# x transposed by VectorE in 32x32 blocks instead of by TensorE, and last layers in equal chunks of four groups, in a recommendation tower on one core

**Profiler page.** How to read it: one execution, slowest core, us unless ns; L and a number is a source line. 1 busy time by engine, 2 the same in 40 slices (tenths; PEclk the granted TensorE clock), 3 DMA queues, 4 the chain that set the end, 5 groups by cost and what they waited for, 6 DMA issues and landing times.

```text
span 488.6 us, 7324 instructions
## 1 busy us (share of the span) xinstructions
PE 417.2 (85%) x2432; PEld 224.8 (46%) x2432; DVE 290.3 (59%) x454; ACT 288.4 (59%) x925; POOL 312.6 (64%) x324
## 2 busy tenths in 40 slices
PE   0006689799999999997788999999999999999977
PEld 0001244346554655542333665554435556575466
DVE  3415776767665776657776776666766676567000
ACT  1002257666777666774667566668866654666752
POOL 4777777777777777777777777777777777000000
PEclk9999688989999999998899999999999999999989
DMA  8575777888787778788888887888888988880000
GB/s 236 112 215 158 225 206 239 225 243 242 215 238 219 260 194 267 204 244 235 202 239 252 247 231 230 221 246 226 230 238 225 258 231 217 221 238 27 1 1 0
DMA packets 43932, 99.66 MB, mean 204 GB/s; under 512 B 9803, under 2 KB 21973, under 8 KB 43766
## 3 DMA queue, kind: packets, MB, share of 16 engines
q1 hardware_dynamic: 32002, 90.37, 61.9%
q0 software_dynamic: 10240, 5.26, 8.0%
q10 hardware_dynamic: 1652, 3.56, 2.7%
HBM read 90.76 MB, written 8.39 MB: 203 GB/s over the span
## 4 chain that ended last, share of the span: by engine, by line
POOL 54%; PE 21%; issue 17%; DMA 4%; ACT 3%; SPq 1%; DVE 0%
POOL gath L172 54%; PE bank_C L351 8%; PE bank_H L351 8%; PE bank_G L351 3%; DMA xh<-xs_d 2%; DMA gath<-in_table,ids_sb 1%; ACT gq L247 1%; PE bank_T L358 1%; DMA base_sb<-in_base 1%; ACT pq L247 1%; ACT xblk L247 0%; PE bank_X L366 0%; ACT top L247 0%; SPq L194 0%; ACT hx L247 0%
## 5 line engine op out<-in xcount | busy, mean ns | idle before, releaser
L172 POOL DMA_INDIRECT gath<-in_table,ids_sb x320 | 312.4, 976 | 102.4 <-issue 97.2
L224 DVE TENSOR_TENSOR z<-op 117x512 f32<-117x512 f32 x448 | 280.1, 696 | 151.3 <-DMA op<-xs_d 115.1
L351 PE MATMUL bank_H<-z,w1s 117*64 117x512 f32 x896 | 226.4, 630 | 45.1 <-DVE z L224 44.9
L351 PEld LDWEIGHTS bank_H<-z,w1s 117*64 117x64 f32 x896 | 56.9, 140 | 143.8 <-issue 103.3
L351 PEld LDWEIGHTS bank_G<-xblk,hx 128*103 128x103 f32 x512 | 70.2, 174 | 55.2 <-issue 39.1
L351 PE MATMUL bank_G<-xblk,hx 128*103 128x156 f32 x512 | 86.6, 314 | 1.0 <-ACT hx L247 0.7
L247 ACT ACTIVATE gq<-bank_G 39x156 f32<-39x156 f32 (+5 forms) x288 | 80.3, 279 | 3.3
L247 ACT ACTIVATE xblk<-bank_X 32x156 f32<-32x156 f32 x256 | 74.3, 290 | 2.2
L247 ACT ACTIVATE pq<-bank_G 64x240 f32<-64x240 f32 (+1 forms) x192 | 64.5, 336 | 14.8 <-PE bank_G L351 10.9
L247 ACT ACTIVATE hx<-bank_T 128x512 f32<-128x512 f32 x32 | 19.3, 603 | 80.0 <-PE bank_T L358 77.7
L247 ACT ACTIVATE hx<-bank_X 128x156 f32<-128x156 f32 x64 | 19.2, 300 | 45.0 <-PE bank_X L366 44.5
(11 more groups left out here) (19 smaller groups left out, 74.5 us busy)
## 6 DMA issues: line engine op xcount, KB each, us to landing
op<-xs_d SPq DMA_DIRECT2D x160, 468.0 KB
gath<-in_table,ids_sb POOLq DMA_INDIRECT x320
xh<-xs_d SPq DMA_DIRECT2D x32, 156.0 KB
xs_d<-gath SPq DMA_DIRECT2D x32, 140.0 KB
xs_d<-gath SPq DMA_DIRECT2D x32, 100.0 KB
w2f<-in_w ACTq DMA_DIRECT2D x1, 1280.0 KB, 9.4
wt_sb<-in_wt ACTq DMA_DIRECT2D x1, 512.0 KB
xs_d<-gath SPq DMA_DIRECT2D x32, 15.0 KB
```

What stands on the lines that cost most here:

```text
L172: pool.indirect_dma_start(out=gath[:, k % NG, j, :], out_offset=None, in_=table, in_offset=bass.IndirectOffsetOnAxis(ap=ids_sb[:, k, j:j + ...
L224: nc.vector.tensor_tensor(z[:, n, cols], op[:, k % NO, a, cols], op[:, k % NO, b, cols], ALU.mult).then_inc(s_z, 1)
L351: return nc.tensor.matmul(dst, lhsT, rhs, start=first, stop=last)
```

**Timings so far.**

- time, median of 3 runs: 490.37 us
- profiled execution, own time: 490.46 us
- its span: 488.6 us
- TensorE matmul busy: 417.2 us (85%)
- VectorE busy: 290.3 us (59%)
- ScalarE busy: 288.4 us (59%)
- GpSimd busy: 312.6 us (64%)
- chain that ended last, by engine: GpSimd 54%, TensorE 21%, issue 17%, DMA 4%, ScalarE 3%
- DMA busy share, 65 to 425 us: 0.83
- TensorE's idle time before x transposes: 15.7 us, of it 15.5 us for xh

**Reference program.**

```python
def _cin_layer(h0, h, W):
    F0, Fi = (h0.shape[1], h.shape[1])
    K = W.shape[1]
    Wr = W.reshape(F0, Fi, K)
    return jnp.einsum('bid,bjd,ijk->bkd', h0, h, Wr)
conv1 = _cin_layer(x, x, W1)                 # W1: 39*39 x 128
hidden1 = conv1[:, :64, :]
final1 = conv1[:, 64:, :]
conv2 = _cin_layer(x, hidden1, W2)           # W2: 39*64 x 128
z = jnp.sum(jnp.concatenate([final1, conv2], axis=1), axis=2)
h = jnp.concatenate([z, dense_ctx], axis=1)  # 208 wide
h = jnp.maximum(h @ W_top1 + b_top1, 0.0)    # 512 wide
h = jnp.maximum(h @ W_top2 + b_top2, 0.0)    # 256 wide
y = h @ W_top3
```

**Patch.** x is now loaded from the scratch tensor as two blocks of 32 fields over 128 partitions (xg), by ScalarE's queue and one turn ahead. VectorE transposes both in 32x32 blocks straight into hx after the seven products of the group, and ScalarE builds xblk from hx with four copies a turn after the copies of `gram`'s outcome; TensorE's x transposes, bank_X and xh are gone. The order of samples within a group changes so that this fits (`sample`, the views of z and of h_sb). The last layers run in eight chunks of four groups, with `conv2`, `final1` and each layer of the network in a turn of its own, apart from the last chunk. For the last group VectorE makes the copies of the hidden values and those to gq.

```diff
-        xh = sb("xh", [XH, NO, HALF])
+        xg = sb("xg", [P, NO, 2, COLS // G4])
         z = sb("z", [ROWS, NP, COLS])
         h_sb = sb("h_sb", [P, HALF])
-        hx = sb("hx", [P, 2, TILES, HXW])
+        hx = sb("hx", [P, 2, TILES, HID + 2 * XB])
         xblk = sb("xblk", [P, 2, TILES, G4, F])
...
-        bank_X = pb("bank_X")
...
@@ -192,13 +180,10 @@
                     if n == 3 and 0 < k < NK - 1:
                         write_rows(sp, k + 1)
                     sp.dma_start(op[:, k % NO, n, :], plane(k, first, step)).then_inc(s_op[k % NO][n], 16)
-                if k >= NO:
-                    sp.wait_ge(s_xt, k - NO + 1)
-                sp.dma_start(xh[:, k % NO, :], xs_d[k, 0:F, :].rearrange("f (h c) -> f h c", h=2)).then_inc(s_xh[k % NO], 16)
                 if k == 0:
...
@@ -223,9 +208,33 @@
                         cols = slice(h * HALF, (h + 1) * HALF)
                         nc.vector.tensor_tensor(z[:, n, cols], op[:, k % NO, a, cols], op[:, k % NO, b, cols],
                                                 ALU.mult).then_inc(s_z, 1)
+                dve.wait_ge(s_xg[k % NO], 32 * (k // NO + 1))
+                if k >= 2:
+                    dve.wait_ge(s_pg, NF * (k - 1))
+                for b in range(2):
+                    last = nc.vector.transpose(hx[:, k % 2, :, HID + b * XB:HID + (b + 1) * XB],
+                                               xg[:, k % NO, b, :].rearrange("p (t c) -> p t c", c=XB))
+                last.then_inc(s_xt, 1)
                 if k == 2:
                     dve.wait_ge(s_w1f, 32)
                     nc.vector.tensor_tensor(w1f[:, :, :], w1f[:, :, :], w1g[:, :, :], ALU.add).then_inc(s_const, 1)
+
+            k = NK - 1
+            dve.wait_ge(s_main, NP * NK)
+            dve.wait_ge(s_ht, k)
+            nc.vector.tensor_copy(h_sb[:, :].rearrange("p (t g d) -> p g t d", t=TH, g=G4),
+                                  bank_H[k % 2][:, :].rearrange("p (g t d) -> p g t d", t=TH, g=G4)).then_inc(s_h, 1)
+            dve.wait_ge(s_ht, NK)
+            dve.wait_ge(s_pg, NF * (k - 1))
+            nc.vector.tensor_copy(hx[:, k % 2, :, 0:HID].rearrange("p (g t) c -> p t g c", g=2),
+                                  bank_T[:, :].rearrange("p (t g c) -> p t g c", t=TH, g=2)).then_inc(s_hT, 1)
+            for j, (t0, t1) in enumerate(FILLS):
+                dve.wait_ge(s_pg, NF * k + j + 1)
+                src = bank_G[(NF * k + j) % 2][:, 0:(t1 - t0) * G4 * F].rearrange("p (s f) -> p f s", f=F)
+                cols = slice((k % RING) * G + t0 * G4, (k % RING) * G + t1 * G4)
+                for p0, n, i0 in GPACK:
+                    last = nc.vector.tensor_copy(gq[p0:p0 + n, :, cols], src[HID:HID + n, i0:i0 + THIRD])
+                last.then_inc(s_gqc, 1)
...
+
+                return bass.AP(xs_d.tensor, (k * XROWS + b * XB) * COLS, [[COLS // G4, G4], [COLS, XB], [1, COLS // G4]])
+
+            def load_x(k):
+                act.wait_ge(s_x[k % NX], written(k))
+                if k >= NO:
+                    act.wait_ge(s_xt, k - NO + 1)
+                for b in range(2):
+                    act.dma_start(xg[:, k % NO, b, :], lanes_x(k, b)).then_inc(s_xg[k % NO], 16)
+
             def copy_hidden(k):
                 act.wait_ge(s_main, NP * (k + 1))
                 if k > 0:
                     act.wait_ge(s_ht, k)
-                copy(h_sb[:, :], bank_H[k % 2][:, :]).then_inc(s_h, 1)
+                copy(h_sb[:, :].rearrange("p (t g d) -> p g t d", t=TH, g=G4),
+                     bank_H[k % 2][:, :].rearrange("p (g t d) -> p g t d", t=TH, g=G4)).then_inc(s_h, 1)
 
             def copy_hiddenT(k):
                 act.wait_ge(s_ht, k + 1)
...
                     act.wait_ge(s_pg, NF * (k - 1))
-                src = bank_X[:, 0:TH * XH].rearrange("p (t f h) -> p t f h", t=TH, h=2)
-                for h in range(2):
-                    tiles = slice(h * TH, (h + 1) * TH)
-                    copy(hx[:, k % 2, tiles, HID:HXW], src[:, :, :, h])
-                    for g in range(G4):
-                        part = slice(g * D, (g + 1) * D)
-                        last = copy(xblk[part, k % 2, tiles, g, :], src[part, :, :, h])
+                for g in range(G4):
+                    part = slice(g * D, (g + 1) * D)
+                    last = copy(xblk[part, k % 2, :, g, :], hx[part, k % 2, :, HID:HXW])
                 last.then_inc(s_xc, 1)
 
             def copy_pg(k):
...
+                        if k >= RING:
+                            act.wait_ge(s_fin, NM * ((k - RING) // CHUNK) + 2)
                     src = bank_G[(NF * k + j) % 2][:, 0:(t1 - t0) * G4 * F].rearrange("p (s f) -> p f s", f=F)
                     cols = slice((k % RING) * G + t0 * G4, (k % RING) * G + t1 * G4)
                     copy(pq[0:HID, :, cols], src[0:HID, 0:ILO])
-                    copy(pq[HID:P, 0:IHI, cols], src[0:HID, ILO:F])
-                    for p0, n, i0 in GPACK:
-                        last = copy(gq[p0:p0 + n, :, cols], src[HID:HID + n, i0:i0 + THIRD])
+                    last = copy(pq[HID:P, 0:IHI, cols], src[0:HID, ILO:F])
+                    if k < NK - 1:
...
-            def transpose_x(k):
-                pe.wait_ge(s_xh[k % NO], 16 * (k // NO + 1))
-                if k > 0:
-                    pe.wait_ge(s_xc, k)
-                for t in range(TH):
-                    last = nc.tensor.transpose(bank_X[:, t * XH:(t + 1) * XH], xh[:, k % NO, t * P:(t + 1) * P], ident_f[0:XH, 0:XH])
-                last.then_inc(s_xt, 1)
...
+                if k == NK - 1 and j >= 2:
+                    pe.wait_ge(s_gqc, j - 1)
                 for n, t in enumerate(range(t0, t1)):
-                    last = matmul(bank_G[(NF * k + j) % 2][0:HXW, n * G4 * F:(n + 1) * G4 * F], hx[:, k % 2, t, :],
+                    last = matmul(bank_G[(NF * k + j) % 2][0:HXW, n * G4 * F:(n + 1) * G4 * F], hx[:, k % 2, t, 0:HXW],
...
+                    zh = z[:, n, :].rearrange("p (g h c) -> p h g c", g=G4, h=2)
                     for h in range(2):
-                        last = matmul(bank_H[k % 2][64 * h:64 * h + HID, :], w1s[:, n, :], z[:, n, h * HALF:(h + 1) * HALF],
+                        last = matmul(bank_H[k % 2][64 * h:64 * h + HID, :], w1s[:, n, :], zh[:, h, :, :],
                                       first=n == 0, last=n == NP - 1)
...
             def mlp2(c):
-                col, n = in_top(c)
-                second, third = mlp_count(c) + MC1, mlp_count(c) + MC1 + MC2
                 for m in range(MC2):
-                    bank = bank_C[(second + m) % 2]
+                    bank = copied(c, 1 + MC1 + m)
                     for kc in range(MC1):
                         if m == 0:
-                            copied(max(mlp_count(c) + kc + 1, second - 1))
-                        elif kc == 0:
-                            copied(second)
-                        last = matmul(bank[:, 0:n], wt2_sb[:, kc, m * P:(m + 1) * P], r1[:, kc, 0:n], kc == 0, kc == MC1 - 1)
+                            copied(c, 3 + kc)
+                        last = matmul(bank[:, 0:CW], wt2_sb[:, kc, m * P:(m + 1) * P], r1[:, kc, :], kc == 0, kc == MC1 - 1)
                     last.then_inc(s_fin, 1)
+
+            def mlp3(c):
+                bank = copied(c, 1 + MC1 + MC2)
                 for kc in range(MC2):
-                    copied(max(second + kc + 1, third - 1))
-                    last = matmul(bank_C[third % 2][0:1, 0:n], wt3_sb[:, kc:kc + 1], r2[:, kc, 0:n], kc == 0, kc == MC2 - 1)
+                    copied(c, 3 + MC1 + kc)
+                    last = matmul(bank[0:1, 0:CW], wt3_sb[:, kc:kc + 1], r2[:, kc, :], kc == 0, kc == MC2 - 1)
                 last.then_inc(s_fin, 1)
...
+                for c in range(NCH):
+                    if k == CONV2_AT[c]:
+                        conv2(c)
                     if k == FINAL1_AT[c]:
                         final1(c)
-                    for t, (a0, b0) in enumerate(TOPS):
-                        if b0 == b and k == MLP1_AT[t]:
-                            mlp1(t)
-                        if b0 == b and k == MLP2_AT[t]:
-                            mlp2(t)
+                    if k == MLP1_AT[c]:
+                        mlp1(c)
+                    if k == MLP2_AT[c]:
+                        mlp2(c)
+                    if k == MLP3_AT[c]:
+                        mlp3(c)
...
-                    transpose_x(k)
                     main(k, (3, 4))
...
-PAIRS = [(0, 4), (4, 8), (8, 16), (16, 24), (24, 28), (28, 32)]
-TOPS = PAIRS
-CONV2_AT = [[(5, 0, 20)], [(9, 0, 20)], [(17, 0, 10), (18, 10, 20)], [(25, 0, 10), (26, 10, 20)], [(29, 0, 20)], [(33, 0, 20)]]
-CONV2_ENDS = [at[-1][0] for at in CONV2_AT]
-FINAL1_AT = [6, 10, 19, 27, 30, 33]
-MLP1_AT = [6, 10, 19, 27, 30, 33]
-MLP2_AT = [7, 11, 20, 28, 33, 33]
+CHUNK = 4
+CONV2_AT = [4 * c + 5 for c in range(8)]
+FINAL1_AT = [4 * c + 6 for c in range(7)] + [33]
+MLP1_AT = [4 * c + 7 for c in range(7)] + [33]
```

(153 more changed lines are left out.)

**Predicted.** It took GpSimd's gathers (12.8 us a group) and TensorE's late turns as close limits; 10 us gained by group 30's main products plus 2 to 3 in the tail made 490.4 - 12.5, or 478 us, 8 in 10 between 468 and 490.

**Outcome.** Change in run time: +4.1%.

The changed kernel takes 511.34 us (median of four runs, 508.96 to 515.05) against 490.56 us; the ratio to the kernel before is 1.041, with a 95% interval from 1.031 to 1.051. Ratios here compare runs in the faster of a kernel's two states alone, while medians hold every run.

A forecast was written before the change was run, and what follows sets the result against it.

The forecast's parts named there:

- a late stretch of TensorE: Chain on TensorE from 368.67 us to group 30's main products at 442.73 us: five turns of 14.8 us each.
- 256 KB against 156 KB: Size of the x load a turn, after against before; expected to take back a little of the gain early on.
- some back early: Unsized loss in the early turns from VectorE's two transposes and the larger x load.
- 490.4 - 12.5: Forecast sum: time before, less 10 us up to group 30's main products and 2 to 3 us in the tail; 478 us.
- 19.7 or a little less: Distance in us from the last gather's start to group 30's main products, a little less without the xh load.
- some 3 us of waits for ScalarE: Waits added to the about 63 us that the last five turns to group 30's main products need, instead of 74.
- five late turns: Turns from 368.67 us to group 30's main products, forecast at about 63 us plus some 3 us of waits, instead of 74.
- 433: Forecast time in us of group 30's main products, 10 us earlier than before.
- 2 to 3: Further us gained in the tail: second-layer work of the chunk before last gone, VectorE sharing the copies.
- The way to slower: x blocks built after all products, ScalarE waiting in order, extra loads delaying planes: 502 us; chance of slower 0.10.
- 0.6 us a turn: Cost over 32 turns in the slower case, from late x blocks, ScalarE's order and delayed planes.
- the late gain: The 10 us by which group 30's main products were to come earlier, through shorter late turns on TensorE.

**Why the prediction was wrong.**

**The main cause of the measured 511 us is how the new x load is laid over the DMA engines.** Its access pattern counts four lanes outermost, and each load leaves four small end packets, so its 128 rows of 1 KB run on four of the sixteen engines, as the Trainium skill's page "DMA: Bandwidth & Descriptors" (section "Why a DMA increments its semaphore by 16 and not by 1") has it for such a pattern. The planes leave thirteen such packets a load, and thirteen and four of sixteen engines have at least one in common. A transfer is counted as landed here at its last mark. The write of a group to the scratch tensor lands 11.8 us after its issue instead of 4.7, SyncE waits for it before it issues the next planes, and a turn of that loop takes 14.1 us, more than the gathers' 12.8. The runs that show it: with x issued by SyncE in both, the kernel took 517.0 us with four outermost and 500.7 us with 32 outermost, for the same bytes and rows, and a turn 14.1 and 12.9 us; with the load added unread to the kernel before, that kernel went from 491.1 to 540.9 us; with nothing but ScalarE's four xblk copies moved behind the last layers' copies, the changed kernel still took 506.5 us.

**An estimate of the busiest engines.** Add up the packet times of a turn on one engine: in the changed kernel's trace an engine that the planes use gets 9.8 us of planes (18721 packets of 219 ns over 32 turns and thirteen engines) and 2.0 us of writes and gathers (spread over sixteen), and an engine that the x load uses as well 3.5 us more, together 15.3 us against the 14.1 us that a turn took. It is an estimate, as it takes the four engines to be among the thirteen, and packet times can overlap. The same sum follows the other runs: 12.5 us in the kernel before (a turn took 12.8), 13.3 with x issued by SyncE and spread (12.9), 16.0 with the load added unread to the kernel before (14.8), and 18.2 with the rows on two engines (18.1). By this estimate thirteen engines were nearly full already in the kernel before, where the mean over sixteen stood at 0.83.

**The bound: right before, wrong after.** The prediction read the gathers (12.8 us a group) and a late stretch of TensorE as the two limits. That holds for the kernel before. It left out the loop of write, landing and planes, because before the gathers paced it and the write landed in 4.7 us. A wait that is hidden by a slower one has no row in the chain.

**The step that failed: the x load priced by its bytes, and then at nothing.** The prediction put 256 KB against 156 KB and "some back early"; its sum, 490.4 - 12.5, holds no term for it. The load brought 1.3 us a turn. Its rows make 14.1 us of packet time a turn (256 packets of 55 ns); over sixteen engines that is an estimated 0.9 us on each, over four 3.5 us. By bytes the prediction was nearly right: with x issued by SyncE in spread rows and the xblk copies moved, the same 256 KB a turn left a median of 482.4 us. They are not free even then: a write landed in 8.9 us instead of 4.7, for the most part hidden under the gathers, but not after them. From the start of the last gather to the main products of group 30 it took 24.8 us in that run, where the prediction had 19.7 or a little less.

**The second step that failed: ScalarE's order.** The prediction added "some 3 us of waits for ScalarE" to five late turns, and nothing before them or in the tail. The four xblk copies of 1.9 us moved from ahead of the copies of `gram`'s outcome to just ahead of the first layer's activations. With the loads spread, TensorE waited up to 2.9 us there, once in each of seven chunks, and ran at the 1.2 GHz level behind it (granted clock 0.50), so that twelve main products took 4.6 instead of 2.8 us. That kernel took 500.7 us, a ratio of 1.022 to the kernel before; putting the copies behind the activations as well gave 482.4 us, a ratio of 0.973, and the chain was mostly the gathers' again. In the changed kernel as it was, this second cost lay under the first up to the tail: mending it alone moved the ratio from 1.041 to 1.034, with intervals that overlap, and in the two traces the main products of group 30 came at 463.0 and 462.9 us, with 45.1 and 41.0 us from there to the end.

**What was right, and what was luck.** The smaller chunks help: alone on the kernel before they gave 482.0 us, a ratio of 0.985. TensorE's transposes and xh could be taken away without loss, but that it pays is not shown: with both costs mended the median of ten runs, 474.8 to 490.9 us, is 482.4 us, the same as with the chunks alone. That the predicted 478 us lies among these runs is in part luck, as two misses offset each other: the main products of group 30 came at 437.6 us where the prediction had 433, and the tail took 4.9 us less than before (41.0 against 45.9) where it had 2 to 3. As the change stood, the tail gained 0.8 us.

**The way to slower.** The prediction named x blocks built late, ScalarE in order and loads that delay the planes, with a chance of 0.10; that was the right group of mechanisms. But its 0.6 us a turn was under half of the 1.3 us that the load brought, and its sum is wrong: 0.6 us over 32 turns is 19.2 us, which on 490.4 with the late gain lost gives 507 to 510 us (with or without the gain in the tail) and not 502. That the right sum lies near the measured 511 us is luck, since the cost a turn was twice as large over fewer turns.

**What stays open.** The pair with four and with 32 outermost differs by two issues of SyncE as well as by the spread. Which engines the four are, and how long each was busy, the records do not say; the shares of an engine are worked out from packet times. Why the unread load cost the kernel before more (50 us) than the change did was not tried further; that kernel also still loads xh, 0.7 us more on an engine by the estimate, which is what its turn was longer by (14.8 against 14.1 us).

**What to carry to other kernels.**

Look at the outermost count of a load's access pattern before its bytes: 4 there made 256 KB a turn into the limit of a kernel that moves 2.8 MB a turn beside it, while the mean DMA share went down. When a copy moves within the program order of an engine, look at what now stands behind it, not only at what it waits for; here 1.9 us of copies a turn ahead of the activations cost about 20 us (500.7 against 482.4 us by the medians, 1.022 against 0.973 by the ratios) as soon as the larger limit was gone. And when a change is several at once, measure the parts alone: the chunks were worth 1.5%, the narrow load cost 3%, and ScalarE's order was hidden under it.

**What the hardware showed.**

- The 256 rows of 1 KB of a turn, in two loads with 4 outermost on ScalarE's queue, landed 16.0 us after the first issue, among 2.8 MB of other traffic a turn; in eight loads with 32 outermost on the same queue they took 10.7 us, and another transfer gained as well: the group's write went from 11.8 to 8.3 us.
- The mean DMA share from 65 to 425 us was 0.83 before, 0.79 with the load on four engines, and 0.87 in the run with both costs mended (the times: 490.6, 511.3 and 482.4 us). With the loads spread and ScalarE's order not mended it was 0.89, at 500.7 us: the mean share does not rank these kernels.
- Issuing a load costs ScalarE about as much for 32 rows as for 128: eight issues in a row took 3.9 us a turn, two took 1.1 us.
- VectorE transposes 128x256 float32 in 32x32 blocks in 0.418 us (the mean of 64), and two in a row in 0.77 us.
